# Early query and key casts, stacks and first scores of a relative-position attention layer in another order, with the bias row computed sooner

## The diff under test

The bias row moves from behind the query stack to the start of the second layer norm, ahead of the warm matmuls and the transposes, and from `ps_s` to `ps_x`; ScalarE copies it first there. The query casts are split by halves of 64 queries (two units): the first halves stand ahead of the first key cast, the second halves behind it. `stack_keys(1)` and its cast come behind the first scores, four warm matmuls are dropped, and the second key cast is shared 4 to 4 head pairs between ScalarE and VectorE, where it was 6 to 2. The scores of units 0, 1 and 2 are interleaved, and `place` says at which count of `evacuated` a pair of them is free.

```diff
@@ -59,7 +59,7 @@
 W_BUFS = 3
 
 
-WARM_NORM, WARM_SPLIT, WARM_END = (7, 3), 4, 2
+WARM_NORM, WARM_END = (7, 3), 2
 
 
 def seat(h):
@@ -294,18 +294,25 @@
         LATER = [slice(P, 2 * P), slice(2 * P, S)]
         N_STORED = 16 * 3 * PARTS
 
-        def cast_queries(copy, share, of_heads):
-
-            rows = slice(HALF * share, HALF * share + HALF)
-            src = ps_x[rows].rearrange("r (h q) -> r h q", h=H)
+        def cast_queries(copy, share, of_heads, units):
+
+            rows, q = slice(HALF * share, HALF * share + HALF), slice(HALF * units, HALF * units + HALF)
+            src = ps_x[rows].rearrange("r (h q) -> r h q", h=H)[:, :, q]
             if of_heads:
-                return copy(qh[rows, 0].rearrange("r (a hp) q -> r hp a q", hp=2)[:, share],
+                return copy(qh[rows, 0, :, q].rearrange("r (a hp) q -> r hp a q", hp=2)[:, share],
                             src.rearrange("r (a hp) q -> r hp a q", hp=2)[:, share])
-            return copy(qq[rows, 0].rearrange("r h (q two) -> r two h q", two=2)[:, share],
+            return copy(qq[rows, 0, :, q].rearrange("r h (q two) -> r two h q", two=2)[:, share],
                         src.rearrange("r h (q two) -> r two h q", two=2)[:, share])
 
 
-        K_SHARE = [4, 6]
+        FIRST_SCORED = [(0, 0), (1, 0), (0, 1), (2, 0), (1, 1), (2, 1)]
+
+        def place(t, pair):
+
+            return FIRST_SCORED.index((t, pair)) + 1 if t < 3 else 2 * t + pair + 1
+
+
+        K_SHARE = [4, 4]
 
         def cast_keys(copy, share, hf):
 
@@ -408,7 +415,7 @@
 
 
                 pe.wait_ge(late_loaded, 16 * N_LATE)
-                pe.matmul(ps_s[:, S:S + P], bv_sb[:].to_broadcast([P, P]), wo_sb[:],
+                pe.matmul(ps_x[:, S:S + P], bv_sb[:].to_broadcast([P, P]), wo_sb[:],
                           start=True, stop=True).then_inc(bias_row_done, 1)
 
             def project_values():
@@ -423,8 +430,8 @@
                 if j == 0 and g > 0 and 0 in chunks:
                     pe.wait_ge(q_ready[g], 64)
                 for c in chunks:
-                    if c % 2 == 0:
-                        at_least(pe, evacuated, 2 * t + c // 2 - 1)
+                    if c % 2 == 0 and t > 0:
+                        pe.wait_ge(evacuated, place(t - 1, c // 2))
                     bank = ps_s[:, COLS * c:COLS * c + COLS]
                     for a in range(H // 2):
                         pe.matmul(bank[:, 2 * UQ * a:2 * UQ * (a + 1)], k2[:, a, P * c:P * c + P],
@@ -583,8 +590,9 @@
 
 
             pe.wait_ge(qkv_loaded, 16 * len(qkv_loads))
+            project_value_bias()
             for hf in range(2):
-                warm(WARM_NORM[hf], ps_x[:, S * hf:S * hf + S])
+                warm(WARM_NORM[hf], ps_x[:, 0:S])
                 transpose_half(1, hf)
                 pe.wait_ge(xnT_made, 2 + hf + 1)
                 if hf == 0:
@@ -594,29 +602,29 @@
 
             pe.wait_ge(stk_loaded, 16)
             pe.wait_ge(x1_made, 2)
+            pe.wait_ge(bias_row_made, 1)
             for i in range(PARTS):
                 stack_queries(i)
             pe.wait_ge(q_left, 1)
             pe.wait_ge(k_left, 2)
-            project_value_bias()
-            warm(WARM_SPLIT, ps_s[:, 0:S])
-            pe.wait_ge(bias_row_made, 1)
             stack_keys(0)
+            pe.wait_ge(tr_step, TR_STEPS)
             pe.wait_ge(q_cast_act, 2)
             pe.wait_ge(q_cast_dve, 2)
-            stack_keys(1)
-            pe.wait_ge(tr_step, TR_STEPS)
             pe.wait_ge(k_cast_act, 1)
             pe.wait_ge(k_cast_dve, 1)
             scores(0, (0, 1))
+            pe.wait_ge(q_cast_act, 4)
+            pe.wait_ge(q_cast_dve, 4)
+            stack_keys(1)
+            scores(1, (0, 1))
             pe.wait_ge(k_cast_act, 2)
             pe.wait_ge(k_cast_dve, 2)
             scores(0, (2, 3))
-            scores(1, (0, 1))
             project_later_queries()
+            scores(2, (0, 1))
             scores(1, (2, 3))
             turn(0)
-            scores(2, (0, 1))
             scores(2, (2, 3))
             spread_max(0)
             scores(3, (0, 1))
@@ -746,7 +754,7 @@
                     if g == 2:
 
                         act.wait_ge(q_stored, 2 * N_STORED)
-                act.wait_ge(scored, NC * t + 2 * pair + 2)
+                act.wait_ge(scored, 2 * place(t, pair))
                 dst = w[g % W_BUFS][:, 2 * pair:2 * pair + 2, :, UQ * j:UQ * j + UQ].rearrange("p c h q -> p (c h) q")
                 src = ps_s[:, 2 * COLS * pair:2 * COLS * (pair + 1)].rearrange("p (a q) -> p a q", q=UQ)
                 act.copy(dst, src).then_inc(evacuated, 1)
@@ -829,10 +837,10 @@
                 act.wait_ge(k_left, hf + 1)
                 act.copy(kp[:, 1, cols], k_rest[:, cols]).then_inc(k_part[1], 1)
 
-            def query_cast(of_heads):
+            def query_cast(of_heads, units):
 
                 act.wait_ge(q_stacked, 1)
-                cast_queries(act.copy, 0, of_heads).then_inc(q_cast_act, 1)
+                cast_queries(act.copy, 0, of_heads, units).then_inc(q_cast_act, 1)
 
             def key_cast(hf):
 
@@ -859,6 +867,8 @@
                 act.copy(qp[:, 1, HALF_S:S], q_rest[:, HALF_S:S]).then_inc(q_part[1], 1)
 
             act.wait_ge(qkv_loaded, 16 * len(qkv_loads))
+            act.wait_ge(bias_row_done, 1)
+            act.copy(bias_row[:], ps_x[:, S:S + P]).then_inc(bias_row_made, 1)
             copy_half(1, 0)
             upper_queries()
             upper_keys(0)
@@ -867,21 +877,21 @@
             middle_keys(0)
             upper_keys(1)
             act.wait_ge(zeroed, ZEROED)
-            query_cast(True)
-            act.wait_ge(bias_row_done, 1)
-            act.copy(bias_row[:], ps_s[:, S:S + P]).then_inc(bias_row_made, 1)
+            query_cast(True, 0)
             middle_keys(1)
-            query_cast(False)
+            query_cast(False, 0)
             key_cast(0)
+            query_cast(True, 1)
+            query_cast(False, 1)
+
+            evacuate(0, 0)
             key_cast(1)
-
-            evacuate(0, 0)
+            evacuate(1, 0)
             evacuate(0, 1)
-            evacuate(1, 0)
             later_queries()
+            evacuate(2, 0)
             evacuate(1, 1)
             later_middle()
-            evacuate(2, 0)
             evacuate(2, 1)
             copy_max(0)
             evacuate(3, 0)
@@ -1012,10 +1022,10 @@
                 dve.wait_ge(k_part[1], 1)
                 dve.tensor_tensor(kp[:, 2, 0:HALF_S], k_rest[:, 0:HALF_S], kp[:, 1, 0:HALF_S], ALU.subtract).then_inc(k_part[2], 1)
 
-            def query_cast(of_heads):
+            def query_cast(of_heads, units):
 
                 dve.wait_ge(q_stacked, 1)
-                cast_queries(dve.tensor_copy, 1, of_heads).then_inc(q_cast_dve, 1)
+                cast_queries(dve.tensor_copy, 1, of_heads, units).then_inc(q_cast_dve, 1)
 
             def key_cast(hf):
 
@@ -1050,10 +1060,10 @@
                 at_least(dve, maxed, t)
                 if t == 0:
                     for n in range(2):
-                        dve.wait_ge(evacuated, n + 1)
+                        dve.wait_ge(evacuated, place(0, n))
                         dve.tensor_tensor(mtmp[:, n], v[:, 2 * n], v[:, 2 * n + 1], ALU.max).then_inc(mtmp_made, 1)
                 else:
-                    dve.wait_ge(evacuated, 2 * t + 2)
+                    dve.wait_ge(evacuated, place(t, 1))
                     dve.tensor_tensor(mtmp[:].rearrange("p c h q -> p (c h) q"),
                                       v[:, 0:2].rearrange("p c h q -> p (c h) q"),
                                       v[:, 2:4].rearrange("p c h q -> p (c h) q"), ALU.max).then_inc(mtmp_made, 1)
```

## The program it belongs to

```python
def attn(x):                      # S = 512, D = 128, H = 16, hd = 8, M = 128
    q, k, v = proj(Wq, bq), proj(Wk, bk), proj(Wv, bv)
    idx = jnp.clip(r[None, :] - r[:, None], -M, M) + M
    rpk, rpv = rel_k[idx], rel_v[idx]
    scores = (einsum('bhqd,bhkd->bhqk', q, k) + einsum('bhqd,qkd->bhqk', q, rpk)) / sqrt(hd)
    w = softmax(scores)
    out = einsum('bhqk,bhkd->bhqd', w, v) + einsum('bhqk,qkd->bhqd', w, rpv)
    return out.reshape(B, S, D) @ Wo.T + bo

x = x + 0.5 * ffn(layernorm(x))   # relu, 128 -> 512 -> 128
x = x + attn(layernorm(x))
x = x + 0.5 * ffn(layernorm(x))
```

## Baseline

| | before |
|---|---|
| time, median of 3 runs | 139.15 us (139.09 to 139.51) |
| time of the profiled execution | 138.75 us |
| its span, slowest core | 136.6 us (cores 135.0 to 136.6) |
| TensorE busy | 121.8 us (89%) |
| VectorE busy | 109.0 us (80%) |
| ScalarE busy | 92.1 us (67%) |
| TensorE in the chain that ended last | 69% |
| VectorE in that chain | 15% |

### One profiled run, no edit

The page is one execution under the profiler, slowest core; times in us unless marked ns, Lnnn a source line. Parts: engine busy times, 40 slices in busy tenths (PEclk is TensorE's granted clock), DMA queues, the critical chain, the costliest instruction groups (busy, mean ns, idle before and its releaser), DMA issues.

```text
span 136.6 us, 6553 instructions; the slowest of 8 cores (135.0 to 136.6 us)
## 1 busy us (share of the span) xinstructions
PE 121.8 (89%) x2998; PEld 105.9 (78%) x2998; DVE 109.0 (80%) x162; ACT 92.1 (67%) x126; POOL 27.0 (20%) x48
## 2 busy tenths in 40 slices
PE   0079988789989999999999999999999989999863
PEld 0067955477979999898999988989989979898552
DVE  6396175956699999999999998999999899733531
ACT  3024916877977998995797789839996628931150
POOL 8567024600780000000000000106000420000230
PEclk9999999999999999999999999999999999999999
DMA  3898611444987163013112000000000000000001
GB/s 90 209 251 323 212 31 33 107 103 112 157 251 178 36 153 57 5 43 82 38 37 49 5 5 0 5 5 5 0 24 5 7 0 5 19 10 5 0 0 38
DMA packets 20378, 9.20 MB, mean 67 GB/s; under 512 B 14208, under 2 KB 19968, under 8 KB 20224
## 3 DMA queue, kind: packets, MB, share of 16 engines
q1 hardware_dynamic: 20352, 8.80, 26.1%
HBM read 6.17 MB, written 2.62 MB: 64 GB/s over the span
## 4 chain that ended last, share of the span: by engine, by line
PE 69%; DVE 15%; issue 4%; ACT 4%; POOL 3%; DMA 3%; DVEq 0%; ACTq 0%; POOLq 0%
PE ps_s L437 12%; PE ps_s L430 9%; PE ps_x L479 7%; PE ps_x L501 6%; PE ps_x L459 5%; PE ps_s L571 4%; PE ps_x L451 4%; DMA weights<-x 3%; DVE mtmp L1057 3%; PE ps_x L580 3%; PE ps_s L479 3%; PE ps_x L515 2%; PE ps_s L442 2%; ACT weights L752 2%; DVE weights L1081 2%
## 5 line engine op out<-in xcount | busy, mean ns | idle before, releaser
L752 ACT COPY weights<-ps_s 128x1024 f32<-128x1024 f32 x32 | 32.1, 1021 | 8.9 <-PE ps_s L437 5.8
L1081 DVE TENSOR_TENSOR weights<-weights,mb 128x2048 f32<-128x2048 f32 (+1 forms) x17 | 36.8, 2171 | 0.0
L760 ACT ACTIVATE weights<-weights 128x2048 f32<-128x2048 f32 (+1 forms) x17 | 30.9, 1820 | 2.2 <-DVE weights L1081 2.2
L437 PE MATMUL ps_s<-qq,tr 128*128 128x32 bf16 x640 | 26.2, 194 | 0.0
L430 PE MATMUL ps_s<-qh,k 128*128 128x64 bf16 x512 | 25.5, 193 | 0.7 <-DVE k L314 0.5
L430 PEld LDWEIGHTS ps_s<-qh,k 128*128 128x128 bf16 x512 | 21.0, 98 | 3.9 <-issue 1.1
L437 PEld LDWEIGHTS ps_s<-qq,tr 128*128 128x128 bf16 x640 | 22.4, 100 | 0.0
L1057 DVE TENSOR_TENSOR mtmp<-weights 128x1024 f32<-128x1024 f32 x15 | 19.1, 1276 | 0.4 <-ACT weights L752 0.3
L1338 POOL TENSOR_TENSOR rstd<-var,minus_half 128x1 f32<-128x1 f32 x4 | 3.2, 788 | 77.0 <-DVE var L1108 77.0
L766 ACT COPY mb<-ps_x 128x512 f32<-128x512 f32 x16 | 9.4, 589 | 4.1 <-PE ps_x L459 4.0
L501 PE MATMUL ps_x<-weights,tv 128*32 128x64 f32 x640 | 12.2, 221 | 0.0
(11 more groups left out here) (152 smaller groups left out, 180.2 us busy)
## 6 DMA issues: line engine op xcount, KB each, us to landing
tv<-relv_ext SPq DMA_DIRECT2D x1, 1536.0 KB, 11.2
qq<-stack_q SPq DMA_DIRECT2D x6, 256.0 KB, 4.5
stack_q<-weights SPq DMA_DIRECT2D x6, 192.0 KB, 3.4
qh<-stack_q SPq DMA_DIRECT2D x6, 128.0 KB, 3.3
weights<-stk SPq DMA_DIRECT2D x1, 576.0 KB, 6.2
stack_q<-weights SPq DMA_DIRECT2D x6, 96.0 KB, 2.7
w_sb<-w SPq DMA_DIRECT2D x2, 256.0 KB, 3.9
stack_q<-weights SPq DMA_DIRECT2D x3, 128.0 KB, 2.8
```

Of the source, the lines that this page charges most:

```text
L437: mm = pe.matmul(cols[:, :, q:q + 2], tr[:, j0:j0 + P], qq[:, g % 2, :, UQ * j + q:UQ * j + q + 2], start=False, stop=(q == UQ - 2), skip_ ...
L752: act.copy(dst, src).then_inc(evacuated, 1)
L760: act.activation(v, v, ACT.Exp, scale=SCALE).then_inc(exped, 1)
L1081: dve.tensor_tensor(v, v, m, ALU.subtract).then_inc(shifted, 1)
```

## Measured

Slower: a run takes 4.6% more time than it did.

The changed kernel takes 145.86 us (median of 4 runs, 144.55 to 146.25), and the kernel before 139.33 us in the same runs (139.09 to 139.54). The ratio is 1.0464, with a 95% interval of 1.0419 to 1.0508: slower by 6.5 us, where about 1.5 us were forecast. The profiled execution took 144.55 us; its cores' spans are 139.7 to 142.4 us.

A forecast was written before the change was run, and what follows sets the result against it. Up to the first scores one chain through TensorE, ScalarE's copies and the query and key casts was taken as the bound. Late bias row +1.3 and reordering +0.3 gave about +1.6 us, taken as +1.5: 140.6 us, range 139.4 to 141.8.

The forecast's parts named there:

- The direction and the mechanism of the wait: Ahead of the second layer norm: TensorE stands still for the late loads, then runs row and warm matmuls; transposes later, slower 0.76.
- The size of the wait: Before the transposes: last load lands at 19.2 to 19.6 us, transposes at about 21.2 us, 1.2 to 1.6 us late.
- The sooner first scores: Query and key casts: half casts of about 0.6 us replace full ones of 1.23, scores(0) starts 1.2 to 1.3 us sooner.
- What is given back in the first scores: First scores: second key cast and evacuations share ScalarE, unit 1 complete about 0.3 us later; reordering alone about +0.3 us.
- The clock: Whole kernel: the forecast's sum held no term for a fall of TensorE's clock.
- At the end: From about 41 us on: TensorE has no gap, so what the first stage loses or wins is carried to the end.

## Looking back

### Why the prediction was wrong

The main cause: the bias row was moved ahead of the second layer norm, but it waits for the whole group of constants that is loaded last. It reads only the output weights of that group, and these landed 1.0 to 2.5 us before the last of the others, by core. In strict order TensorE stood still until the last had landed, 1.3 to 2.9 us by core, then ran the row (0.3 us), and only then the seven warm matmuls and the transposes that start the attention. On the slowest core these came at 22.49 us, where they came at 19.68 us on the slowest core of the kernel before: 2.8 us later. With only the bias row moved, the kernel took 144.8 us against 139.8 (ratio 1.035); with the same move and the wait taken away, the output weights being loaded with the query and key weights, it took 139.7 us (ratio 1.000); with the whole change and the wait taken away it took 141.7 us (ratio 1.013), where the change as it is has a ratio of 1.046. So the wait is worth about 3.3% of 139.3 us (1.046 less 1.013), or 4.6 of the 6.5 us; by the intervals, 3.3 to 5.9 us. The middle of this is more than the idle time and the row together (1.6 to 3.2 us in the profile of the change); stretches at half the clock that follow the wait on some cores count in it. The rest is the new order of casts and scores: with the bias row put back in its old place the changed kernel took 141.2 us (ratio 1.013).

- **The direction and the mechanism of the wait: right.** The forecast said that TensorE would stand still for the late loads, then do the row and the warm matmuls, with the transposes behind them. The trace shows 2.60 us idle, 0.3 us of the row and 1.5 us of warm matmuls on the slowest core. These 1.5 us stand ahead of the transposes in both kernels and add nothing at full clock.
- **The size of the wait: this is the step that failed.** The forecast had the transposes 1.2 to 1.6 us late, from a last load that is issued at 12.2 us and lands at 19.2 to 19.6 us. It took the shortest of four times to landing on core 3 of the kernel before (7.0 us, of 7.0 to 8.2). The last of these loads is the one that took 8.2 us:

```profile
L341 SPq DMA_DIRECT2D relv_far<-relv_ext x1: 695/695/695, 12.2 to 12.2; - x1
DMA to landing us min/median/max: 8.2/8.2/8.2
```

So it landed at 20.4 us. With that, the same sum gives transposes about 2.6 us late (an estimate: 20.4 us, 0.1 us until the row starts, 0.3 us of the row, 1.5 us of warm matmuls, less 19.68 us), and 2.8 us were measured between the slowest cores. It was also done for one core alone. In that same trace the last loads land at 18.5 to 20.4 us and the feed-forward step ends at 16.8 to 18.3 us, by core; on core 5 the two are 3.45 us apart (16.77 and 20.22 us), and its span was only 0.1 us under the slowest. With 0.3 us for the row, this core gives an estimate of about +3.6 us for the wait.
- **The sooner first scores: right in size, in part by another way.** 1.2 to 1.3 us were forecast from the half casts, and from the transposes to the first score the trace has 7.80 us in place of 8.97, that is 1.17 us less. With the bias row left in its old place there were 8.27 us, so only 0.7 us come from the casts without the row's move.
- **What is given back in the first scores: right in kind, too small.** The forecast had the whole reordering at +0.3 us, with unit 1 complete in SBUF 0.3 us later. On core 0, counted from the transposes, it was complete after 16.1 us before and after 16.9 us in the changed kernel, 0.8 us later. On a core at full clock the trace has +1.84 us from the first score to the second spread of a maximum, `spread_max(1)` (14.11 against 12.27), less the 1.17 us: +0.68 us. The second pair of unit 0 is what slips: it waits for the second key stack, its cast, and behind that for unit 1's first pair, so that on core 0 it is in SBUF 6.3 us after the first score (36.62 less 30.32), where before it was 3.6 us (30.96 less 27.38). VectorE has 2.08 us of idle time ahead of its second half of the maximum, and TensorE waits 0.34 and 0.68 us for ScalarE's evacuations.
- **The clock: at nothing in the sum, and it failed too.** Between the slowest cores of the two profiles, stretches at half the clock make about 2 of the 5.8 us: 0.53 us at the first scores, and most of the 1.78 us by which the end took longer. The change removes four warm matmuls and leaves TensorE idle for 1.83 us ahead of the first scores, where it idled 0.46. On five of the eight cores the granted clock then stood at 0.50, which is 1.2 of 2.4 GHz, over the first scores and the second key stack (1.37 to 1.47 us in place of 0.83 us for that stack), for another 0.5 to 0.7 us. On core 4 the fall came under the warm matmuls, after an idle stretch from 17.6 to 20.07 us, and the row and they took 1.5 us more. Which of the two, the idle time or the missing warm matmuls, brings the fall at the first scores was not tested. The Trainium skill, "TensorE: Matmul & The Clock Gate", Part 1, says that the gate has just these two levels and reacts to how busy the array has recently been; the traces agree, with 0.50 and 1.00 as the only levels held.
- **At the end.** Four cores of the changed kernel fell to half the clock after a quiet stretch in the last 10 us, and took 97.5 to 97.9 us from the second spread to the end, where the four others took 95.8 to 96.3. Core 5 of the kernel before fell there too (97.1 us). The lists are the same there. The forecast took TensorE to have no gap from 41 us on, and here it has some. With the bias row moved and no wait, three cores fell there as well, and that kernel's time is unchanged. But over all places and runs compared, a mean granted clock below 0.99 is more frequent in the changed kernel: 25 of 32 cores, 20 of 32 with its wait taken away, and 29 of 104 for the kernel before. Why a given core falls was not settled, nor how much of the 4.6 us of the wait is such stretches.

The order of the loads was only half of the remedy. With the 1.5 MB load of `tv` issued behind the late loads, these took 3.5 to 5.7 us to land (medians by core) in place of 6.0 to 8.4, and the kernel took 143.3 us. The Trainium skill, "DMA: Bandwidth & Descriptors", section "Queues, rings and completion order", says that each DMA engine takes up one queue's descriptors in order; the shorter landing once the large load is behind agrees. Yet single loads still took 6.2 to 7.2 us on four cores, and what held those was not found.

### What to carry to other kernels

When work is moved ahead of a barrier, list everything it waits for, and read when the last of it lands on every core. Read it from that load's own time, not from the shortest of its group: here 8.2 us in place of 7.0 us makes the estimate 2.6 us in place of 1.5. The core that was slowest before need not be the one that loses most. If filler or critical work stands behind such a wait in a strictly ordered list, it comes later by the whole wait; either load the operand with the group that is needed anyway, or leave the work where its operands have long been there. A reordering that starts the first stage sooner has to be followed to the point where both kernels have the same state: here 1.17 us won ahead of the first score had become a loss of 0.68 us some 14 us later.

### What was not expected of the hardware

- Taking the seven warm matmuls out from between the wait and the transposes gave no gain that could be measured. With them ahead of the wait, the transposes followed the row after 0.3 to 0.6 us in place of 1.8, but on six of eight cores the chain to the first score ran partly at half clock and took 9.2 to 10.3 us in place of 7.8; the time was 145.4 us beside 145.9, not told apart by the intervals. The loads landed later in that execution too, so this does not show that the place of the warm matmuls brought the fall.
- After the wait TensorE's clock fell on some cores and not on others: with the bias row moved alone, on three of eight (2.5 to 3.8 us idle), while one core that had stood still for 3.6 us kept its full clock.
- Loads of 4 KB took 5.6 to 8.7 us from issue to landing in the changed kernel when issued behind the 1.5 MB one, and 3.0 to 7.2 us ahead of it.
